# Constant products streamed by TensorE in five gaps, and the late batches' router moved ahead of the first context units

**Profiler page.** How to read it: one execution, slowest core, us unless ns; L and a number is a source line. 1 busy time by engine, 2 the same in 40 slices (tenths; PEclk the granted TensorE clock), 3 DMA queues, 4 the chain that set the end, 5 groups by cost and what they waited for, 6 DMA issues and landing times.

```text
span 456.3 us, 6587 instructions
## 1 busy us (share of the span) xinstructions
PE 406.9 (89%) x2186; PEld 309.0 (68%) x2188; DVE 259.3 (57%) x504; ACT 208.1 (46%) x390; POOL 219.2 (48%) x356
## 2 busy tenths in 40 slices
PE   7999999999886799999999999899969995687494
PEld 7667778877775388888888885577636884232242
DVE  1577898999923254511101003497595885389785
ACT  3465686767652142221122204554223355786452
POOL 5359577888865410211011111576765663364053
PEclk9999999999998599999999999899988998599559
DMA  8229991000000227655463304200000000000023
GB/s 245 93 83 304 394 379 46 13 24 25 26 23 31 71 82 275 225 166 187 158 230 122 121 24 122 85 1 1 0 0 1 0 0 1 2 1 0 1 69 115
DMA packets 20974, 42.74 MB, mean 94 GB/s; under 512 B 2399, under 2 KB 15762, under 8 KB 18768
## 3 DMA queue, kind: packets, MB, share of 16 engines
q1 hardware_dynamic: 19056, 37.06, 24.3%
q0 software_dynamic: 1888, 5.30, 3.3%
HBM read 31.56 MB, written 11.14 MB: 94 GB/s over the span
## 4 chain that ended last, share of the span: by engine, by line
PE 63%; DVE 11%; issue 10%; POOL 9%; ACT 4%; DMA 1%; ACTq 0%; SPq 0%; POOLq 0%; DVEq 0%
PE ps L730 48%; PE ps L800 5%; PE ps L826 4%; POOL wbuf L665 3%; PE ps L763 2%; POOL rstd L529 2%; POOL wbuf L685 1%; DMA w0b<-in_w 1%; DVE wbuf L1847 1%; DVE hmaxs L1803 1%; DVE wbuf L1708 1%; PE ps L962 1%; DVE wbuf L1845 1%; DVE pool L1496 1%; PE ps L776 1%
## 5 line engine op out<-in xcount | busy, mean ns | idle before, releaser
L1330 ACT ACTIVATE pool<-ps,b 128x256 f32<-128x256 f32 x64 | 26.8, 471 | 70.5 <-PE ps L730 70.4
L730 PE MATMUL ps<-dspT,wbuf 128*128 128x256 f32 x256 | 57.0, 381 | 0.0
L730 PE MATMUL ps<-wbuf,pool 128*128 128x256 f32 x256 | 56.4, 379 | 0.0
L640 POOL DMA_INDIRECT expert_rows_by_token<-pool,eids x16 | 15.7, 982 | 82.1 <-DVE pool L1651 79.7
L1651 DVE TENSOR_TENSOR pool<-ps,b 128x512 f32<-128x512 f32 x8 | 5.5, 691 | 84.3 <-PE ps L730 84.3
L730 PEld LDWEIGHTS ps<-wbuf,pool 128*128 128x128 f32 x256 | 48.6, 190 | 6.6
L730 PEld LDWEIGHTS ps<-dspT,wbuf 128*128 128x128 f32 x256 | 48.4, 191 | 6.7 <-issue 0.3
L553 POOL TENSOR_TENSOR pool<-pool,rden 128x1232 f32<-128x1232 f32 x16 | 36.1, 2257 | 10.7 <-DVE rden L1512 10.7
L1230 ACT ACTIVATE xn<-x,nmr,rstd 128x256 f32<-128x256 f32 (+1 forms) x48 | 26.2, 594 | 24.5 <-POOL nmr L531 23.0
L1212 ACT COPY pool<-ps 104x512 f32<-104x512 f32 x48 | 26.5, 586 | 18.8 <-PE ps L826 18.8
L730 PE MATMUL ps<-w1b,w0b 128*128 128x512 bf16 (+1 forms) x94 | 24.6, 412 | 5.8 <-DVE w1b L1781 3.4
(11 more groups left out here) (228 smaller groups left out, 867.1 us busy)
## 6 DMA issues: line engine op xcount, KB each, us to landing
wbuf<-in_w SPq DMA_DIRECT2D x16, 1024.0 KB, 5.0
dispatched<-pool SPq DMA_DIRECT2D x4, 514.0 KB, 7.5
dsp<-dispatched SPq DMA_DIRECT2D x8, 257.0 KB, 5.6
expert_rows_by_token<-pool SPq DMA_DIRECT2D x4, 512.0 KB, 12.9
pool<-expert_rows_by_token SPq DMA_DIRECT2D x8, 256.0 KB, 5.3
out<-x SPq DMA_DIRECT2D x8, 256.0 KB, 2.2
x<-in_x SPq DMA_DIRECT2D x1, 1280.0 KB, 7.9
w0b<-in_w SPq DMA_DIRECT2D x4, 256.0 KB, 7.1
```

The lines of the kernel that those rows point to most:

```text
L640: gp.indirect_dma_start(out=ytok, out_offset=bass.IndirectOffsetOnAxis(ap=eids[:, bass.ds(r.n * 2 + t, 1)], axis=0), in_=yex[:, r.parity, ...
L730: return pe.matmul(o, l, r, start=(k == 0), stop=(k == n - 1))
L1330: act.activation(hid[:, r.parity, f], ps[:, 2 + f // 2, (f % 2) * CAP:(f % 2 + 1) * CAP], ACT.Gelu_apprx_tanh, bias=b1[:, bass.ds(r.n * FK ...
```

**Timings so far.**

| what | value |
|---|---|
| median of 3 runs (lowest, highest) | 458.32 us (457.52, 458.48) |
| the profiled execution: time, and its span | 458.09 us, 456.3 us |
| TensorE products, share of the span | 406.9 us, 89% |
| VectorE, ScalarE, GpSimd busy | 259.3, 208.1, 219.2 us |
| mean granted clock of TensorE | 0.928 |
| granted clock in 148-152, 152-156, 156-158, 158-160 us | 0.50 each |
| granted clock in 340-342 and 342-344 us | 0.50, 0.50 |
| granted clock in 384-396 us | 0.50 |
| granted clock in 422-444 us | 0.50 |

**Computes.**

```python
x = x + tanh(g_xattn[0]) * attention(layernorm(x), ctx)            # 16 heads
# experts: logits -> argmax -> position by cumulative sum -> dispatch, 2 products, return
mask1 = one_hot(argmax(softmax(xn @ wg)))
loc   = cumsum(mask1) - 1;  mask1 *= loc < C
h     = gelu(einsum('ecm,emf->ecf', dispatched, w1) + b1)
x = x + tanh(g_ffn[0]) * combine(einsum('ecf,efm->ecm', h, w2) + b2)
# autocorrelation
corr = irfft(rfft(Q) * conj(rfft(K)));  w, idx = top_k(corr.mean(-1), 5)
x = x + tanh(g_xattn[1]) * (sum_k softmax(w)_k * roll(V, idx_k)) @ Wo + bo
# quantised gated layer: scale needs the maximum over all of x, then over all of h
xq = fake_quant(xn, sigmoid(clip_x) * max(abs(xn)) / 127)
h  = fake_quant(silu(xq @ wg_q.T) * (xq @ wu_q.T), sigmoid(clip_down) * max(abs(h)) / 127)
x = x + tanh(g_ffn[1]) * (h @ wd_q.T)
```

**Modification.**

`stream(n, bank)` issues n products of a matrix of ones with a constant, 128x256 elements in f32, into a bank of PSUM whose content nobody reads. Calls are put at the end of routing (3, 2 and 22 products), after the context units behind the experts (7), behind the context units that cover the delays (15, behind a new wait for a copy of ScalarE), ahead of the last two turns of the normalised x (9 and 7), around the two turns of the first and second maximum (13, 21 and 13), and behind each batch of the last product (2). The last three rounds of `body` on TensorE are written out, with the router of batch 6 ahead of `kv_time(0)` and `kv_time(1)` behind the router of batch 7. On VectorE the two `bias_kv` move: the first into round B + 1, the second directly behind the loop.

```diff
@@ -729,6 +729,11 @@
             def mm(o, l, r, k, n):
                 return pe.matmul(o, l, r, start=(k == 0), stop=(k == n - 1))
 
+            def stream(n, bank):
+
+                for _ in range(n):
+                    pe.matmul(ps[:, bank, 0:TQ], onesf[:], dft[:, 0], start=True, stop=True)
+
             def k0(c, n):
                 cols = slice(n * B * TC // 2, (n + 1) * B * TC // 2)
                 for k in range(DK):
@@ -899,12 +904,6 @@
                 if b.valid:
                     turn(b, 1, 0)
                     turn(b, 1, 1)
-                if r.n == B:
-                    pe.wait_ge(ld["w1a"], 16)
-                    pe.wait_ge(ld["dft"], 16)
-                    pe.wait_ge(ms.sem, ms.at(p))
-                    kv_time(0)
-                    kv_time(1)
                 if pp.valid:
                     router(pp)
                 if b.valid:
@@ -944,12 +943,28 @@
             v0(3)
             pe.wait_ge(ld["small"], 48)
             pe.wait_ge(ld["w0o"], 16)
-            for n in range(B + 3):
+            for n in range(B):
                 body(Round(0, n, B))
-            pe.wait_ge(x1s.sem, x1s.at(Round(0, B - 1, B)))
+            late, last = Round(0, B - 2, B), Round(0, B - 1, B)
+            positions(late.shift(-1))
+            project(last)
+            turn_router(late)
+            router(late)
+            pe.wait_ge(ld["w1a"], 16)
+            pe.wait_ge(ld["dft"], 16)
+            pe.wait_ge(ms.sem, ms.at(last))
+            kv_time(0)
+            positions(late)
+            stream(3, 6)
+            turn_router(last)
+            stream(2, 6)
+            router(last)
+            kv_time(1)
+            positions(last)
+            pe.wait_ge(x1s.sem, x1s.at(last))
             kv_freq(0)
             kv_freq(1)
-
+            stream(22, 6)
 
             def dsp_turn(r):
                 pe.wait_ge(lddsp[r.parity], 16 * (r.half + 1))
@@ -1034,6 +1049,7 @@
             kv_freq(2)
             pe.wait_ge(ewp, 7)
             kv_freq(3)
+            stream(7, 6)
 
 
             def xspec(r):
@@ -1082,6 +1098,8 @@
             kv_freq(5)
             kv_time(6)
             kv_time(7)
+            pe.wait_ge(eKF, 12)
+            stream(15, 6)
             pe.wait_ge(tk.sem, tk.per)
             for k in range(DK):
                 ins = pe.transpose(ps[:, 3, TQ + k * P:TQ + (k + 1) * P], wts[:, 0, k * P:(k + 1) * P], ident[:])
@@ -1133,6 +1151,8 @@
                     project1(r.shift(-1))
                 if r.n == 3:
                     pe.wait_ge(eKF, 2 * B)
+                if r.n > B:
+                    stream(9 if r.n == B + 1 else 7, 3)
                 if r.shift(-3).valid:
                     turn_x(r.shift(-3))
             pe.wait_ge(ld["idft"], 16)
@@ -1147,6 +1167,7 @@
                 pe.wait_ge(ready, value + 1)
                 pe.matmul(ps[:, 2, P:P + 1], onesf[0:1, :], am2[0:1, :], start=True, stop=True).then_inc(pMX, 1)
             largest_of_all(sc, 1)
+            stream(13, 3)
 
             def gate_up(r):
                 if r.n:
@@ -1169,7 +1190,10 @@
                     ins.then_inc(pGU.sem, 1)
             for n in range(NQ):
                 gate_up(Round(0, n, NQ))
+            pe.wait_ge(hh.sem, hh.at(Round(0, NQ - 1, NQ), VC.index(2) + 1))
+            stream(21, 0)
             largest_of_all(hmx, NMAX)
+            stream(13, 0)
 
             def down_last(r):
                 pe.wait_ge(hqv.sem, hqv.at(r))
@@ -1180,6 +1204,7 @@
                         n = P if m < IK - 1 else TAIL
                         ins = mm(ps[:, r.parity, t * D:(t + 1) * D], hq[0:n, r.parity, m, t * P:(t + 1) * P], wdT[0:n, m], m, IK)
                 ins.then_inc(pDN.sem, 1)
+                stream(2, 3)
             rounds(pe, down_last, B, 0, B - 1, 1, B // 2)
 
 
@@ -1555,6 +1580,9 @@
                     largest(n, 0)
                 if p3.valid:
                     place(p3)
+                if r.n == B + 1:
+                    dv.wait_ge(ld["bias"], 64)
+                    bias_kv(dv, 0)
                 if n.valid:
                     less_max(n, 0)
                 if r.n == 0:
@@ -1592,6 +1620,7 @@
             sums(first, 1)
             for n in range(B + 3):
                 body(Round(0, n, B))
+            bias_kv(dv, 1)
 
 
             dv.reciprocal(grec[:], gsum[:]).then_inc(bulk, 1)
@@ -1606,11 +1635,6 @@
             dv.tensor_scalar(clips[:], clips[:], QMAX, QMAX, ALU.mult, ALU.add).then_inc(sch, 1)
             dv.wait_ge(sch, 1)
             dv.reciprocal(clipr[:], clips[:]).then_inc(sch, 1)
-
-            dv.wait_ge(ld["bias"], 64)
-
-            for n in range(2):
-                bias_kv(dv, n)
 
 
             def quantise(m, v, o):
```

**Predicted.** TensorE was taken to wait for chains through other engines and then work at half clock, with the added products filling its idle times. The terms sum to 11.5 us, less 1 for overrun, giving 448.0 us; range 444.0 to 452.0.

**After the run.** New time over old: 1.0081, so slower.

The kernel became slower: 462.36 us, the median of 4 runs (461.89 to 462.49), against 458.40 us (457.52 to 459.30) of the kernel before in the same runs; the ratio is 1.0081 (95% interval 1.0059 to 1.0103). The forecast was 448.0 us.

A forecast was written before the change was run, and what follows sets the result against it.

The forecast's parts named there:

- the price: In every filled gap: one added product costs 0.216 us at full clock, so 22 cost 4.8 us and 7 cost 1.5.
- The rival in the forecast: All gaps: stream fails to hold the clock, each product costs 0.43 us, total 470 us; slower was given 0.03.
- The end of routing: Last router through experts' first turns: sorted rows come 3 us earlier, first turns at full clock add 0.7, together 3.7 us.
- The experts' return: Behind the experts: 16 products fall from 5.16 to 3.45 us at full clock, of which 1.5 us stay.
- The delays: Path to the rolled spectra: half of 16 products' 3.73 us goes, and some of the turns, 2.0 us.
- The first maximum: Turns gain 1.0 us; gate and up products only about 1.0, since ScalarE and VectorE pace that stage.
- The second maximum: Last product's first batch falls from 3.0 to 1.5 us, then VectorE's quantising becomes the limit: 2.3 us.
- The 1 us taken off: Over all gaps: 1 us subtracted from the summed gain for products that outlast their gap.

**Why the prediction was wrong.**

**The main cause.** The streamed products outlast the gaps that they fill, because one of them costs 0.43 us and not 0.216. In the first four gaps this used up what the full clock and the reordering gave; at the second maximum it cost more than they returned. Before the change TensorE stood idle there, ahead of the turn of the maximum and ahead of the last product:

```profile
424.37 0.37 PE L1146 MATMUL ps<-ident,am 128*1 128x128 f32 x1 [5.12 <-DVE am L1820]
...
428.85 6.09 PE L730 MATMUL ps<-pool,wbuf 128*128 128x256 bf16 x24 [3.16 <-DVE wbuf L1847]
```

The 21 products put into the 5.12 us took 9.33 us, and the 13 put into the 3.16 us took 5.88. The last product so began 7.10 us later than before (435.95 against 428.85 us), of which 6.15 came up after 417 us; the last stage gave 2.73 of it back. With only these two streams cut to 10 and 6 products the kernel took 455.33 us, 0.8% under the kernel before in the same series; with every stream halved, 445.81 us, 3.1% under it.

**The step that failed** is the price: "One costs 13.82 / 64 = 0.216 us at full clock", and with it "22 cost 4.8 us and 7 cost 1.5 us, about what the gaps have room for". The row in the chain of waits, 13.82 us and x64, counts records, and each f32 product of 128x256 leaves two, so 13.82 us were 32 products, at 0.43 us each. This could be seen beforehand: an expert runs 16 products up and 16 down in the code, and the page lists 256 records of each form for 8 experts, where the code has 128:

```profile
L730 PE MATMUL ps<-dspT,wbuf 128*128 128x256 f32 x256 | 57.0, 381 | 0.0
```

In the changed kernel 128 streamed products left 256 records. The 22 products took 9.66 us, the 7 took 3.19, the 15 took 6.64. The heading above the row of 13.82 us made the same error and called them 64 products. The forecast's terms for the clock also say products where they mean records, but they were worked out from the rows' own times and lose nothing by it.

The page "FP8 and Floating Point Precision" of the Trainium skill says, in the section TensorE Precision Notes, that a true f32 product takes four passes through the array. The trace agrees: 24 bf16 records of 512 columns took 5.46 us, about 0.22 each and so 0.11 per 256 columns, and an f32 product of 256 columns took 0.43, close to four times that.

**That TensorE's clock is halved after it stands idle, and that streaming holds it, was right.** The mean granted clock was 0.928 before, 0.935 to 0.949 with the reordering and no stream, 1.00 throughout the changed kernel, and still 0.995 with half the products. The rival in the forecast, that the stream would not hold the clock and each product would cost 0.43 us for that reason (470 us), had the right cost for a wrong reason: the clock held, and the products cost 0.43 us at 2.4 GHz.

**The end of routing: right in mechanism, hidden by the price.** The forecast gave 3.7 us: the last router at full clock, the sorted rows 3 us earlier and 0.7 from the first turns. ScalarE normalised the last batch at 141.55 us and not 143.06 (1.5 us sooner, where 1.9 was forecast), the last scatter started at 150.02 and not 152.41, and GpSimd read the sorted rows at 156.51 and not 158.95, so 2.4 us earlier. But 22 products kept TensorE until 160.2, and the experts' second turn came 0.32 us later than before. With half the products it came 3.69 us earlier.

**The experts' return** was forecast at 1.5 us. With half the products 0.60 us came: TensorE then waited 0.61 us for ScalarE's second normalised batch, a wait that the half clock had covered. This term was too large.

**The delays** were forecast at 2.0 us, and 1.92 us came with half the products. In the changed kernel the turn of the delays stood at 343.40 us and not 341.37, and the faster products behind it gave just that back: the first product of the rolled spectra began at 349.98 us and before at 349.93.

**The first maximum** was forecast at 2.0 us (1.0 from the turns, 1.0 from the gate and up products), and 1.67 us came with half the products, although their stream behind it fell to a clock of 0.57 from 382 to 386 us in that trace and outlasted its gap by about 1 us.

**The second maximum** was forecast at 2.3 us; 3.84 came with half the products, 3.54 of them in the last stage. The forecast let the half clock cost time in one batch of the last product only. The chain of the kernel before has three batches at 3.09 us and the last at 1.81, so an estimate from these rows is three times 1.28, or 3.8 us:

```profile
428.85 3.09 PE ps L730 x12
...
435.26 3.09 PE ps L730 x12
...
441.61 3.09 PE ps L730 x12
...
450.50 1.81 PE ps L730 x12
```

In this stage the changed kernel paid once more: two products behind each batch take 1.06 us in the chain and set its pace at 2.7 us a batch on TensorE, which costs 0.81 us against one product behind each.

**The 1 us taken off** for products that outlast their gap was the forecast's only place for the overrun, which came to 16.09 us between the traces with full and with halved streams. Halved, the 22 products of the end of routing take 4.91 us, about what the forecast gave the full 22 (4.8), and the kernel took 445.81 us, within the stated range of 444.0 to 452.0. That its trace gains 11.72 us where the terms add to 11.5 is partly luck: the experts' return gave 0.9 us less than forecast and the second maximum 1.5 more. (Taken from 458.32 us, 10.5 us give 447.8; the forecast wrote 448.0.)

**The reordering** is not to blame: without any stream the kernel took 455.91 us, 1.0% under the kernel before. From there the halved streams gain another 10.1 us.

**What to carry to other kernels.**

Filling an idle TensorE to keep its clock pays only if the filling ends before what the gap waits for; too much goes onto the chain of work that ends last, too little leaves a short idle rest. So size each filling by its gap and err to the short side: here half of each filling left at most 1.2 us idle and kept the mean clock at 0.995. Before pricing an instruction by a group of records, divide the records by the instructions that the code issues: here one f32 product was two records. The sign of an overrun in a profile is a wait that has vanished: work that had idle time and a releaser ahead of it now starts exactly where the filling ends.

**What the runs showed of the hardware.**

- Half the products held the clock nearly as well as all of them: mean granted clock 0.995 (profiled) and 0.999 (three other runs) against 1.00, although TensorE stood idle up to 1.2 us at a time behind the streams. Where it fell, to 0.57 on average between 382 and 386 us, 12 streamed records took 4.54 us, where 12 at full clock took 2.86. TensorE had stood idle for 1.07, 1.19 and 0.37 us shortly before.
- The kernel before varies with the clock it is granted: its runs beside the experiments went from 457.97 us at a mean granted clock of 0.938 to 464.15 us at 0.914. The changed kernel stayed within 461.89 and 462.49 us and the one with half the products within 445.06 and 446.41. The same idle gaps do not always cost the same; that their filling narrows the spread fits this, but the series and the numbers of runs differ, and of ten runs with only the second maximum's streams halved one took 461.35 us at a mean clock of 0.989, the others 455.10 to 455.96 at 0.999 or 1.00.
- With the reordering and no stream at all the clock fell near 145 us, behind idle stretches of TensorE of only 1.21 and 0.73 us with short products between them: the granted clock was 1.00 in 142 to 144 us, where TensorE was busy for 1.12 of the 2 us, and 0.63 in 144 to 146 us. With half the products the idle stretches at this place were 0.64 and 0.30 us, and the clock stayed at 1.00 from 140 to 150 us.
